# The merged map and g by tiles; mixing takes two neighbouring kx per matmul

**Profiler page.** One profiled execution on the slowest core, in us unless ns is written; L12 is line 12 of the kernel. 1 busy time (PEld: TensorE's weight loads), 2 busy tenths in 40 slices (PEclk: granted clock), 3 DMA queues, 4 the chain that ended last, 5 costly groups with the idle time before them and its releaser, 6 DMA issues. The chain is left out here.

```text
span 401.6 us, 9124 instructions; the slowest of 8 cores (394.9 to 401.6 us)
## 1 busy us (share of the span) xinstructions
PE 312.6 (78%) x3828; PEld 225.5 (56%) x3828; DVE 188.5 (47%) x426; ACT 174.7 (43%) x327; POOL 90.3 (22%) x106
## 2 busy tenths in 40 slices
PE   1776878764645978999999999999965647698971
PEld 0222326554544867899999666434764636375640
DVE  0233443531310383455665665677261201589992
ACT  2565763220100482445545655677131101676840
POOL 0001301000000690055462100000000000699850
PEclk9999999886867755999999999999985768758665
DMA  7999997089994004554545431390079995079997
GB/s 194 315 339 338 351 348 277 11 273 321 323 330 150 29 0 139 196 188 161 200 155 170 158 104 54 95 317 22 12 249 312 307 321 173 40 308 359 349 352 267
DMA packets 17780, 86.43 MB, mean 215 GB/s; under 512 B 2432, under 2 KB 3276, under 8 KB 11468
## 3 DMA queue, kind: packets, MB, share of 16 engines
q1 hardware_dynamic: 16704, 85.21, 63.2%
q10 hardware_dynamic: 1036, 0.64, 0.7%
HBM read 69.07 MB, written 16.78 MB: 214 GB/s over the span
## 5 line engine op out<-in xcount | busy, mean ns | idle before, releaser
L187 PE MATMUL k_banks<-k_x,k_rows_h 128*64 128x512 f32 x256 | 63.7, 619 | 21.7 <-DMA k_x<-in_x 21.6
L842 PE MATMUL k_banks<-k_wscaled,p_xt 128*128 128x128 f32 x512 | 68.8, 292 | 1.5 <-DVE k_x L928 1.5
L842 PEld LDWEIGHTS k_banks<-k_wscaled,p_xt 128*128 128x128 f32 x512 | 64.9, 205 | 5.7 <-DVE k_x L928 3.8
L666 POOL CAST p_ring<-p_y 102x408 fp32r<-102x408 f32 x48 | 40.9, 912 | 97.6 <-DVE p_y L589 57.1
L928 DVE TENSOR_TENSOR k_x<-k_x,k_banks 128x1024 f32<-128x1024 f32 x32 | 39.0, 1221 | 48.2 <-ACT k_banks L890 48.2
L890 ACT ACTIVATE k_banks<-k_banks 128x1024 f32<-128x1024 f32 x32 | 32.2, 1008 | 46.1 <-PE k_banks L762 46.1
L187 PEld LDWEIGHTS k_banks<-k_x,k_rows_h 128*64 128x64 f32 x256 | 15.9, 138 | 50.5 <-issue 32.7
L439 ACT ACTIVATE first_squares<-k_x 128x1024 bf16<-128x1024 f32 x32 | 33.5, 1048 | 18.7 <-DMA k_x<-in_x 18.7
L1045 DVE TENSOR_TENSOR k_x<-k_x,k_banks 128x1024 f32<-128x1024 f32 x32 | 37.7, 1214 | 3.9 <-PE k_banks L996 3.9
L996 PE MATMUL k_banks<-p_g,k_inv_h 102*128 102x512 f32 x64 | 31.6, 589 | 6.1 <-DVE k_x L1045 4.4
L454 DVE COPY f_rows<-k_banks 128x512 f32<-128x512 f32 x16 | 11.1, 692 | 45.1 <-PE k_banks L187 45.1
(11 more groups left out here) (111 smaller groups left out, 406.1 us busy)
## 6 DMA issues: line engine op xcount, KB each, us to landing
w_ring<-in_w SPq DMA_DIRECT2D x22, 1024.0 KB, 9.3
k_x<-in_x SPq DMA_DIRECT2D x16, 1024.0 KB, 30.7
p_xt<-in_xt SPq DMA_DIRECT2D x32, 512.0 KB, 3.7
out<-k_x SPq DMA_DIRECT2D x32, 512.0 KB, 5.0
f_w<-in_w SPq DMA_DIRECT2D x8, 1024.0 KB, 7.0
m_y_more<-in_w SPq DMA_DIRECT2D x3, 1024.0 KB, 8.3
first_raw_sel<-in_sel ACTq DMA_DIRECT2D x1, 242.0 KB
f_cols<-in_cols_w SPq DMA_DIRECT2D x1, 136.0 KB, 2.2
```

The lines of the kernel that those rows point to most:

```text
L187: mm = self.nc.tensor.matmul(self.pd(n)[RP * a:RP * (a + 1)], self.k["rows_h"][:, j * RP:(j + 1) * RP], src(a, j), start=(j == 0), stop=(j ...
L666: self.nc.gpsimd.tensor_copy(to, src.broadcast_to(to.shape)).then_inc(self.repeated, 1)
L842: nc.tensor.matmul(by_column[:, :, 2 * i:2 * i + 2], xt[:, slot(n), (i * J + j) * P:(i * J + j + 1) * P], k["wscaled"][:].rearrange("p (o ...
```

**Old kernel.**

- time of the profiled execution: 403.52 us
- its span (slowest core): 401.6 us
- PE busy: 312.6 us, 78%
- DVE, ACT, POOL busy: 188.5, 174.7, 90.3 us
- DMA: 86.43 MB, mean 215 GB/s

**Computes.**

```
# x (8, 256, 256, 64); gn: each pair of channels to mean 0 and variance 1 over the image
v  = gn(x)
F  = rfft2(v)                               # ortho
Y  = 0;  Y[ky<16, kx<16] = F @ w0;  Y[last 16 rows, ky<16] = F @ w1    # 64x64 complex per mode
x  = x + silu(irfft2(Y) + v @ W_res + b_res)
v  = gn(x)
F  = rfftn(v)                               # forward
Y  = 0;  Y[first 16 and last 16 rows, 17 columns] = kernel @ F         # 64x64 complex per mode
x  = x + irfftn(Y)
```

**Change tried.** A matmul of the mixing takes kx and kx+1 where both lie in the group: 32 stationary columns, 16 per kx, and 128 moving ones, 64 per kx. The products of one kx with the other's weights land in rows that a select table per parity leaves out. Modes are ordered by sign, then kx. g is stored tile by tile. Memory is laid out again: the first mixing has eight weight slots, six of them loaded early, in place of four; the second has seven, all loaded early, in place of five with four early. Transfers of xt and of weights are interleaved in stage two.

```diff
@@ -67,12 +67,14 @@
 L0 = Layer(16)
 L1 = Layer(17)
 YR = SPLITS * L1.KYR
-SEL = YR + L1.KY + SET - 2
+SEL = YR + L1.KYR + L1.KY + SET - 2
+PARITIES = 2
+PAIR = SET * VECS
 
 
 def mode_at(kx, sign):
 
-    return 2 * kx if sign and kx < KX - 1 else 2 * kx - 1 if kx else 0
+    return (KX - 1) * sign + kx - sign
 
 
 def signs_of(kx):
@@ -106,12 +108,9 @@
     lo[2 * L1.KYR:3 * L1.KYR, 2] = -1
     out["lo"] = lo
 
-    sel = np.zeros((P // QUADRANT, QUADRANT, 2, 2, SEL))
-    for y in range(SET):
-        for ab in range(2):
-            for part in range(RI):
-                for split in range(SPLITS):
-                    sel[:, y * VECS + ab * RI + part, ab, split % 2, L1.KY - 1 + split * L1.KYR + part * L1.KY + y] = 1
+    sel = np.zeros((P // QUADRANT, QUADRANT, PARITIES, 2, SEL))
+    for y, parity, ab, part, high in np.ndindex(SET, PARITIES, 2, RI, 2):
+        sel[:, parity * PAIR + y * VECS + ab * RI + part, parity, ab, L1.KYR + L1.KY - 1 + high * 2 * L1.KYR + part * L1.KY + y] = 1
     out["sel"] = sel.reshape(P, -1)
     out["ident"] = np.eye(P)
     out["ones"] = np.ones((P, 2))
@@ -476,8 +477,8 @@
     def arrived(self, eng, r):
         eng.wait_ge(self.loaded[r % self.SLOTS], 16 * (r // self.SLOTS + 1))
 
-    def at(self, r, mode):
-        return self.slots[r % self.SLOTS][:, mode * C:(mode + 1) * C]
+    def at(self, r, mode, modes):
+        return self.slots[r % self.SLOTS][:, mode * C:(mode + modes) * C]
 
 
 class Mix:
@@ -532,13 +536,16 @@
     def select(self, pe, n):
         for l, parts, done in ((0, self.yh, self.high), (1, self.yl, self.low)):
             pe.wait_ge(done, n + 1)
+            first = L1.KY - 1 - (SET * n - self.skipped) + L1.KYR * (1 - l)
             for g, ab in self.ORDER:
-                rows = slice(QUADRANT * g, QUADRANT * g + SET * VECS)
-                first = L1.KY - 1 - (SET * n - self.skipped)
-                to = self.region(g, ab)
+                rows = slice(QUADRANT * g, QUADRANT * (g + 1))
                 to_first = ab == 0 or self.BANK_OF[g, 0] != self.BANK_OF[g, 1]
-                mm = self.nc.tensor.matmul(to, self.sel[rows, ab, l, first:first + YR], parts[rows, n, 0:to.shape[1]], start=(n == 0 and l == 0 and to_first),
-                                           stop=(n == self.sets - 1 and l == 1), skip_group_check=True)
+                to = self.region(g, ab).rearrange("p (k c) -> p k c", c=C)
+                of = parts[rows, n, 0:to.shape[1] * C].rearrange("p (k c) -> p k c", c=C)
+                for parity in range(PARITIES):
+                    mm = self.nc.tensor.matmul(to[:, parity::2], self.sel[rows, parity, ab, first:first + YR], of[:, parity::2],
+                                               start=(n == 0 and l == 0 and to_first and parity == 0), stop=(n == self.sets - 1 and l == 1),
+                                               skip_group_check=True)
         if n == self.sets - 1:
             mm.then_inc(self.turned, 1)
 
@@ -553,16 +560,18 @@
             pe.wait_ge(self.staged_d, len(self.of_b) * (r + 1))
             if starts and n >= self.PY:
                 pe.wait_ge(self.low, n - self.PY + 1)
-            for slot in range(KSLOTS):
+            for slot in range(0, KSLOTS, PARITIES):
                 for sign in range(SIGNS):
                     for g in range(KX_GROUPS):
                         kx = KGROUP[g] + slot
-                        if kx < KGROUP[g + 1] and sign in signs_of(kx):
-                            mm = nc.tensor.matmul(self.sums(n)[QUADRANT * g:QUADRANT * g + SET * VECS, slot * C:(slot + 1) * C],
-                                                  self.xw[at][:, kx, sign], self.weights.at(r, mode_at(kx, sign)),
-                                                  start=(starts and slot == 0 and sign == signs_of(kx)[0]),
-                                                  stop=(at == SET - 1 and sign == signs_of(kx)[-1]),
-                                                  skip_group_check=True)
+                        modes = [m for m in (kx, kx + 1) if m < KGROUP[g + 1] and sign in signs_of(m)]
+                        if modes:
+                            rows, first = PAIR * (modes[-1] - kx + 1), slot + modes[0] - kx
+                            mm = nc.tensor.matmul(self.sums(n)[QUADRANT * g:QUADRANT * g + rows, first * C:(first + len(modes)) * C],
+                                                  self.xw[at][:, sign, kx * PAIR:kx * PAIR + rows],
+                                                  self.weights.at(r, mode_at(modes[0], sign), len(modes)),
+                                                  start=(starts and slot == 0 and sign == 0),
+                                                  stop=(at == SET - 1 and sign == 1), skip_group_check=True)
             if r == 0 and self.with_bias:
 
                 zero = self.sums(0)[0:1, 0:C]
@@ -614,8 +623,6 @@
 
         free(pool)
         for n in range(SET):
-            if n == SET - 1:
-                self.spectrum.summed(pool)
             self.nc.gpsimd.memset(self.xw[n][:], 0.0).then_inc(self.xw_zeroed, 1)
 
     def vector(self, dve):
@@ -686,10 +693,10 @@
         self.summed, self.high, self.done = (t.sem(f"{tag}_{n}") for n in ("summed", "high", "done"))
 
     def place(self, t):
-        self.g = t.sb("g", [SPLITS * IR, 2, C, QW], F32R)
+        self.hi = t.sb("g_hi", [SPLITS * IR, self.HIGHS, BANK], F32R)
+        self.g = t.sb("g", [SPLITS * IR, 2 * QT, C, WB], F32R)
         self.y = t.sb("y", [YR, IR * C], F32R)
         self.columns = Columns(self.nc, self.sems, self.tag, self.y, t.sb("ring", [YR, Columns.SLOTS, Columns.BLOCK * SPLITS * IR], F32R))
-        self.hi = t.sb("g_hi", [SPLITS * IR, self.HIGHS, BANK], F32R)
 
     WIDE = 2
     FIRST = WIDE * GB
@@ -742,9 +749,9 @@
         dve.wait_ge(self.high, m + 1)
 
         def by_channel(sums):
-            return sums.rearrange("r (c q w) -> r c q w", q=wide, w=QW)
-
-        to = self.g[:, q % 2:q % 2 + wide, first:first + channels].rearrange("r q c w -> r c q w")
+            return sums.rearrange("r (c i w) -> r c i w", i=wide * QT, w=WB)
+
+        to = self.g[:, q % 2 * QT:(q % 2 + wide) * QT, first:first + channels].rearrange("r i c w -> r c i w")
         self.nc.vector.tensor_tensor(to, by_channel(self.ps[0:SPLITS * IR, m % self.BANKS]), by_channel(self.hi[:, m % self.HIGHS].bitcast(F32)),
                                      ALU.add).then_inc(self.done, 1)
 
@@ -759,7 +766,7 @@
     def rows(self, z, n, j):
 
         q, i = divmod(n, QT)
-        return self.nc.tensor.matmul(z, self.k["inv_h"][:, j * P:(j + 1) * P], self.g[:, q % 2, :, i * WB:(i + 1) * WB],
+        return self.nc.tensor.matmul(z, self.k["inv_h"][:, j * P:(j + 1) * P], self.g[:, q % 2 * QT + i],
                                      start=False, stop=True, skip_group_check=True)
 
 
@@ -814,12 +823,21 @@
         for n in range(TILES):
             if n >= XT:
                 sync.wait_ge(pixels, n - XT + 1)
-            elif n >= 2:
-                sync.wait_ge(mix.mixed, L0.KY)
+            else:
+                sync.wait_ge(mix.mixed, XT_OVER[n])
             sync.dma_start(xt[:, slot(n)], d["xt"][n]).then_inc(xt_in[n % XT], 16)
+            if n == XT:
+                sync.wait_ge(mix.turned, 1)
+                weights.load(sync, 0)
+            if n == XT + 2:
+                sync.dma_start(cols_w1, d["cols_w1"]).then_inc(cols_in, 16)
+            if n in (FIRST_UNIT + 3, FIRST_UNIT + 5):
+                weights.load(sync, 1 + (n - FIRST_UNIT - 3) // 2)
+        sync.wait_ge(pixels, TILES - 2)
+        G.all_done(sync)
+        weights.load(sync, 3)
         sync.wait_ge(pixels, TILES)
-        sync.dma_start(cols_w1, d["cols_w1"]).then_inc(cols_in, 16)
-        for r in range(weights.early):
+        for r in range(4, weights.early):
             weights.load(sync, r)
 
     def tensor(pe):
@@ -1053,12 +1075,12 @@
 
 
     SLOT = MODES * C
-    G_SIZE, Y_SIZE, XT = 2 * C * QW, SPLITS * IR * C, 3
+    G_SIZE, XT = 2 * C * QW, 3
 
     def spec_size(lay):
         return KX * 2 * lay.KYR
 
-    XW = [P, KX, SIGNS, SET * VECS]
+    XW = [P, SIGNS, KX * PAIR]
 
     def sets_shape(lay):
         return [P, -(-lay.KY // SET), KSLOTS * C]
@@ -1068,71 +1090,64 @@
...
+        k["inv_w"], k["sel"] = t.sb("inv_w", [YR, W], F32R), t.sb("sel", [P, PARITIES * 2 * SEL], F32R)
+        S, RING = SLOT, 4
+        XTS = XT * J * PAIRS * P
+        with Tiles(nc, "w0") as p:
+            ring0 = p.sb("ring", [P, 6, S])
+            spec0 = p.sb("spec", [P, spec_size(L0)])
+            k["a_u"], k["a_rows"] = p.sb("u", [P, V, FR, C]), p.sb("rows", [P, Forward.BUFS, BANK])
+            k["a_wide"], k["a_cols"], k["wdiag"] = p.sb("wide", [P, 1 + V, P]), p.sb("cols", [P, V * 2 * 2 * L0.KYR]), p.sb("wdiag", [P, P])
+            k["a_inv_h"] = p.sb("raw_inv_h", [SPLITS * IR, H])
+        late0_at = 6 * S + spec_size(L0)
+        with Tiles(nc, "late0", late0_at) as p:
```

(93 more changed lines are left out.)

**Estimate beforehand.** The prediction took weight loads to bound both mixings and TensorE the pixel stage between them. It summed 16.5 (first mixing) + 11 (second) + 5 (pixel stage) - 1 (selects) = 31.5 us off 404.4, giving 373 us, range 364 to 383.

**After the run.** The kernel now needs 6.5% less time.

The kernel takes 377.77 us (median of four runs, 377.26 to 379.18), against 404.16 us for the kernel before on the same chip: ratio 0.9346, 95% interval 0.9311 to 0.938. That is 26.4 us less, where 31.5 were forecast.

A forecast was written before the change was run, and what follows sets the result against it.

The forecast's parts named there:

- Both mixings are bound by the weight loads: Both mixing stages: DMA 0.98 to 0.99 busy, about 3.3 us per load, TensorE standing in gaps up to 4.85 us.
- The pairing leaves TensorE's time as it is and is off the path: Mixing rounds: 32 matmuls become 18, columns stay, TensorE stays near 1 to 2 us per round, off the path.
- First mixing, forecast 16.0 us with its selects: First mixing: 16.5 us saved by earlier weight loads, less about 0.5 us for twice as many select matmuls.
- second, forecast 10.5: Second mixing: 11 us saved (10 from loads, 1 for the start), less about 0.5 us for more select matmuls.
- three loads moved into the idle stretch of DMA ahead of it: Before the first mixing: two more early loads and two into late slots fill 10 us of nearly idle DMA, 9.9 us.
- two transfers of xt no longer ahead of the last weights: First mixing: the first two xt transfers no longer come ahead of the remaining weights, 3.3 us.
- waits of loads for their slots: First mixing: slack after the first rounds, when a load waits for its slot, goes, about 3.5 us.
- three more early loads: Second mixing: seven loads early instead of four, hidden under the pixel stage; three at 3.3 us are 10 us.
- g by tiles, forecast 5 us: Pixel stage: contiguous instead of strided reads of g save 0.19 us per tile, 6 us over 32 tiles, taken as 5.
- The way to the other side: Mixings: lower granted clock and held-up xt make both bound by TensorE, gain eaten, 406 us; chance of slower 0.03.
- The three terms: Whole kernel: first mixing 16.5 us, second mixing 11, pixel stage 5, less 1 for selects, together 31.5 us off.

**Why the total came near and its reasons did not.**

**The main cause: fewer instruction blocks for TensorE, with the slots to use it.** TensorE's instructions are loaded in 16 KB blocks, one per 126 to 128 pairs of weight load and matmul. The mixings gave 20.6 of the 25.3 us by which the span fell, 18.5 of them idle time of TensorE. In the first, 1092 pairs became 708, which is 8.5 blocks of 128 pairs against 5.5. Before, TensorE stood 20.6 us in seven gaps there, each ending 1.2 to 1.5 us after a block of the instruction queue had landed; after, 11.2 us in four. With the pairing alone undone the kernel took 399.54 us (0.9821 of before, where the full change is at 0.9346), although all the new slots and early loads were there, and the gaps were back at 16.6 us in six.

**"Both mixings are bound by the weight loads": wrong, and the step that failed.** It read gaps labelled "issue" as waits for weights, because DMA was 0.98 to 0.99 busy. DMA was full, but TensorE waited for instructions, whose blocks came late while it was full: with the weight loads of both mixings left out the gaps of the first fell from 20.6 to 7.6 us, and blocks came every 4.0 us instead of 6.2 to 7.1. The time grew ahead of a block's packet, not in it: under the loads the packets started 4.0 to 6.1 us after the landing before, without them 2.5 to 3.1. What holds them up there stays open. A wait for weights looks different: with the pairing kept and the old number of slots, TensorE waited 16.0 us in 11 waits that name the load, and the kernel took 396.34 us (0.9734).

**"The pairing leaves TensorE's time as it is and is off the path": first half right, second wrong.** A round takes 2.13 us after and about 2.0 before at granted clock 0.50. But the number of pairs was on the path, as the run with the pairing undone shows. A second test is weaker: when matmuls of one column brought the number of pairs back to that of before, the first mixing took 53.0 us (52.8 before), and the kernel 402.6 us, 0.9991 of before; but at 28 ns a pair these matmuls ran for 10.7 us of that mixing themselves.

**The two halves need each other.** Old slots with pairing: 0.9734. New slots and layout with one kx per matmul: 0.9821, of which the layout of g is part. Both: 0.9346. In us of 404.2 these are 10.8, 7.2 and 26.4. With few pairs and few slots, weights bind; with many pairs, instructions bind and early weights help little. After the full change both show in the second mixing: 7.5 us of gaps on issue and 1.5 us of waits that name a weight load.

**First mixing, forecast 16.0 us with its selects, measured 11.9; second, forecast 10.5, measured 8.6.** The first was summed from three loads moved into the idle stretch of DMA ahead of it (9.9 us), two transfers of xt no longer ahead of the last weights (3.3) and waits of loads for their slots (3.5); the second from three more early loads. Filling the idle stretch did happen (342 GB/s from 60 to 70 us and 309 from 70 to 80, where it was 287 and 12). The blocks left take longer, though: 40.9 us for 5.5 blocks is 7.4 us each, against 52.8 for 8.5, 6.2 each. As for xt, it was issued behind the last weights before as well as after. Holding it back until the mixing was over shortened the mixing by 2.6 us (1.5 in the median of the cores) and gave that back in a wait for xt of 3.3 us.

**g by tiles, forecast 5 us, measured 2.7.** TensorE reads g twice per tile. The mechanism was right, its size was not: two reads went from 0.62 to 0.55 us, not to the 0.43 taken by halving a time at granted clock 0.50. With that layout alone undone the pair was at 0.63 us, the tiles took 3.7 us longer, and the kernel 383.19 us (0.9403, with an interval that overlaps that of the full change a little).

**The way to the other side**, a granted clock lowered by denser mixings and transfers among the tiles that hold up xt, for 406 us, didn't come. The granted clock over each mixing was 0.76 after, against 0.73 before, and stage two got shorter.

So the forecast of 373 us (364 to 383) held by luck in part: it left out what bound the mixings, and the 26.5 us that it priced for them as weight loads came near the 20.6 us that mostly fewer instruction blocks gave. The three terms make 31.5 us, where those stretches gave 23.3; another 2.0 us came from stretches for which it had no term.

**What to carry to other kernels.**

When TensorE stands inside a loop that waits for no semaphore and the profile says "issue", count the instructions between the gaps; if the count is constant, compare the gaps' ends with the packets of the instruction queue. A stream of short matmuls under a full DMA was bound here by the number of instructions, not by columns, and wider matmuls paid though the time per round stayed the same. More slots and earlier loads paid in full only once that limit was lifted, so test the two together as well as apart. A filler that restores a count has a running time of its own: measure it before the run is read as a test of the count.

**What the runs showed of the hardware that was not expected.**

- In the first mixing, instruction blocks came every 6.2 to 7.1 us under a full DMA with four weight slots, 7.1 to 8.1 us with eight, and every 4.0 us with DMA otherwise empty; TensorE runs the 128 pairs of a block in 2.17 us at full clock. The gaps of 7.6 us that stayed with DMA empty show that blocks were not far enough ahead to cover even 4.0 us.
- A matmul of 1 x 1 with one moving column and its weight load takes 28 ns of TensorE in a row of 24, while a pair with 64 columns takes 17 ns at full clock (2.17 us for 128) and 32 ns at half (4.03 us for 127).
- Two contiguous reads of 512 columns that follow one another take 0.55 us at full clock to the next group, 0.275 us each and not half of the 0.43 us seen at granted clock 0.50; two reads in runs of 8 elements take 0.62 to 0.63 us.
